# A graph network kernel: adjacency items dealt 12, 8, 8 over three edge passes, ScalarE's edge step moved to the front, item one-hots read in three pieces

## The diff under test

Three things. PLAN now gives the difference pass three items in each group (12 per sixteen steps, before 10), the first attention pass two (8, before 10) and the second two as before; the ring has four buffers in every pass, where the first two had five. ScalarE's body now begins with the exponent or the absolute value of the group, then takes the third item of the group before (if there is one), the copy of the transposed one-hots and the group's first two items; before, the copy and the first item came ahead of it. And VectorE's item one-hots are now 516 and 132 wide, compared against index tables whose rows are held in three pieces with a gap of two elements after each; TensorE reads the first 512 and 128 columns of the result.

```diff
--- before.py
+++ after.py
@@ -45,10 +45,11 @@
 LOW = 10
 T4 = 4
 W4 = T4 * P
+WIDE, NARROW = 3 * 172, 3 * 44
 NW = -(-NT // T4)
 ITEMS = STEPS + NT * (NW - 1)
 CLASSES = NT * NW
-PLAN = {"diff": (0, (3, 2, 3, 2), 5), "att0": (10 * STEPS // PB, (3, 2, 3, 2), 5), "att1": (20 * STEPS // PB, (2, 2, 2, 2), 4)}
+PLAN = {"diff": (0, (3, 3, 3, 3), 4), "att0": (12 * STEPS // PB, (2, 2, 2, 2), 4), "att1": (20 * STEPS // PB, (2, 2, 2, 2), 4)}
 SLOTS = 28 * STEPS // PB
 SPARE = NW * P * NT
 QJ = 7
@@ -130,8 +131,9 @@
         TILE = [sb(f"TILE{o}", [P, STEPS], I32) for o in range(2)]
         IDX = [sb(f"IDX{o}", [P, STEPS], I32) for o in range(2)]
         SCR = sb("SCR", [P, 7296])
-        ITEM = sb("ITEM", [P, 2 * W4 + 5 * (W4 + P) // 2])
-        IOTA512 = sb("IOTA512", [P, W4], F16)
+        ITEM = sb("ITEM", [P, 2 * W4 + 5 * (WIDE + NARROW) // 2])
+        IOTAW = sb("IOTAW", [P, 3, WIDE // 3 + 2], F16)
+        IOTAN = sb("IOTAN", [P, 3, NARROW // 3 + 2], F16)
         IOTA = sb("IOTA", [P, P])
         IDENT = sb("IDENT", [P, P])
         ONES = sb("ONES", [P, P])
@@ -198,8 +200,8 @@
         KEPT = STG[2]
         XS = [Xf[:, at:at + TG * D].rearrange("p (t d) -> p t d", t=TG), ITEM[:, 0:TG * D].rearrange("p (t d) -> p t d", t=TG)]
         assert TG * D <= 2 * W4
-        OHD = ITEM[:, 2 * W4:2 * W4 + 5 * W4 // 2].bitcast(F16).rearrange("p (r w) -> p r w", r=5)
-        OHS1 = ITEM[:, 2 * W4 + 5 * W4 // 2:].bitcast(F16).rearrange("p (r w) -> p r w", r=5)
+        OHD = ITEM[:, 2 * W4:2 * W4 + 5 * WIDE // 2].bitcast(F16).rearrange("p (r w) -> p r w", r=5)
+        OHS1 = ITEM[:, 2 * W4 + 5 * WIDE // 2:].bitcast(F16).rearrange("p (r w) -> p r w", r=5)
         STORE = {"diff": TILE[0][32:33, :], "att0": TILE[1][32:33, :], "att1": TILE[0][64:65, :]}
         XA = Q
         IOTAK, REACHED = ACC[:, 0:ITEMS], ACC[:, ITEMS:2 * ITEMS]
@@ -923,7 +925,7 @@
 
                     pe.wait_ge(ad["built"], i + 1)
                     pe.wait_ge(ad["kept"], i + 1 + restarts)
-                    nc.tensor.matmul(CLASS_SUM[k % 2], OHS1[:, k % ring, :], OHD[:, k % ring, :], start=False, stop=True,
+                    nc.tensor.matmul(CLASS_SUM[k % 2], OHS1[:, k % ring, 0:P], OHD[:, k % ring, 0:W4], start=False, stop=True,
                                      skip_group_check=True).then_inc(ad["summed"], 1)
 
                 def body(it, u):
@@ -1230,8 +1232,8 @@
                                          R[0][:, 0:512], ACT.Copy).then_inc(s["oht"], 1)
 
                 base, per, ring = PLAN[name]
-                before = PASSES.index(name)
-                used = sum(sum(p) // r for _, p, r in [PLAN[k] for k in PASSES[:before]]) * (STEPS // PB)
+                passes = PASSES.index(name)
+                used = sum(sum(p) // r for _, p, r in [PLAN[k] for k in PASSES[:passes]]) * (STEPS // PB)
                 turn = sum(per) // ring
 
                 def item(it, i, k, ring):
@@ -1248,10 +1250,7 @@
 
                 def body(it, u):
                     gi = it * 4 + u
-                    own = items_of(name, it, u)
-                    if exists(gi + 2):
-                        copy(it if u < 2 else it + 1, (u + 2) % 4)
-                    item(it, *own[0])
+                    before = (it, u - 1) if u else (it - 1, 3)
                     wait(act, s, "att", gi + 1)
                     if kind == "att":
                         wait(act, s, "agg", gi - 1)
@@ -1259,11 +1258,16 @@
                             .then_inc(s["ex"], 1)
                     else:
                         nc.scalar.activation(M[:, u % 2, :, 0:D], PROD[:, :, :], ACT.Abs).then_inc(s["msg"], 1)
-                    for each in own[1:]:
+                    if not (isinstance(gi, int) and gi == 0):
+                        for each in items_of(name, *before)[2:]:
+                            item(before[0], *each)
+                    if exists(gi + 2):
+                        copy(it if u < 2 else it + 1, (u + 2) % 4)
+                    for each in items_of(name, it, u)[0:2]:
                         item(it, *each)
 
-                act.wait_ge(ad["opened"], before + 1)
-                if before:
+                act.wait_ge(ad["opened"], passes + 1)
+                if passes:
                     ins = nc.scalar.activation(CLASS_SUM[0], KEPT, ACT.Copy)
                 else:
                     ins = nc.scalar.activation(CLASS_SUM[0].rearrange("p (k w) -> p k w", w=D),
@@ -1272,9 +1276,11 @@
                 copy(0, 0)
                 copy(0, 1)
                 per_group(act, body)
-                if before < 2:
+                for each in items_of(name, GROUPS // 4 - 1, 3)[2:]:
+                    item(GROUPS // 4 - 1, *each)
+                if passes < 2:
                     last = base + sum(per) * STEPS // PB
-                    act.wait_ge(ad["kept"], last + before + 1)
+                    act.wait_ge(ad["kept"], last + passes + 1)
                     act.wait_ge(stored[2], 16 * (used + turn * (STEPS // PB)))
                     nc.scalar.activation(KEPT, CLASS_SUM[0], ACT.Copy)
                 end_phase(act, "act")
@@ -1600,7 +1606,8 @@
             V.tensor_tensor(KEND[:, 0:STEPS], KEND[:, 0:STEPS], IOTAK[:, 0:STEPS], ALU.add).then_inc(ad["ends"], 1)
             V.memset(ONES16C, 1.0)
             c.link(V.tensor_tensor(JCOL, JCOL, STARTS0[:, :], ALU.add))
-            V.tensor_copy(IOTA512[:, :], IOTAK[:, 0:W4])
+            V.tensor_copy(IOTAW[:, :, 0:WIDE // 3], IOTAK[:, 0:WIDE].rearrange("p (a b) -> p a b", a=3))
+            V.tensor_copy(IOTAN[:, :, 0:NARROW // 3], IOTAK[:, 0:NARROW].rearrange("p (a b) -> p a b", a=3))
             c.link(V.tensor_copy(IOTAK16[:, 0:ITEMS], IOTAK))
             V.tensor_scalar(MARKS[0][:, 0:ITEMS], IOTAK16[:, 0:ITEMS], JCOL, None, ALU.is_ge).then_inc(ad["reach"], 1)
             dve.wait_ge(ad["endt"], 1)
@@ -1746,8 +1753,8 @@
                     first = PLAN[name][0] + ring
                     if not isinstance(i, int) or i >= first:
                         dve.wait_ge(ad["summed"], i - (ring - 1))
-                    V.tensor_scalar(OHS1[:, k % ring, :], IOTA512[:, 0:P], LOK[:, bass.ds(i, 1)], None, ALU.is_equal)
-                    V.tensor_scalar(OHD[:, k % ring, :], IOTA512[:, :], DREL[:, bass.ds(i, 1)], None, ALU.is_equal)\
+                    V.tensor_scalar(OHS1[:, k % ring, :].rearrange("p (a b) -> p a b", a=3), IOTAN[:, :, 0:NARROW // 3], LOK[:, bass.ds(i, 1)], None, ALU.is_equal)
+                    V.tensor_scalar(OHD[:, k % ring, :].rearrange("p (a b) -> p a b", a=3), IOTAW[:, :, 0:WIDE // 3], DREL[:, bass.ds(i, 1)], None, ALU.is_equal)\
                         .then_inc(ad["built"], 1)
 
                 def body(it, u):
```

## The program it belongs to

```python
x = x + L0(relu(layernorm(x)))   # h = f @ Wn.T + bn; |h[dst] - h[src]| per edge, summed over edge_index[0]
x = x + L1(relu(layernorm(x)))   # 2 layers of graph attention, 8 heads: exp(q[dst].k[src]) * v[src], summed
x = x + L2(relu(layernorm(x)))   # relu(D^-1/2 A D^-1/2 x @ W + b)
x = x + L3(relu(layernorm(x)))   # sigmoid(gcn(relu(gcn(x, W1)), W2) @ Wd + bd)
```

## Baseline

| what | value |
|---|---|
| median of 3 runs | 7105.87 us (7094.47 to 7110.97) |
| profiled execution | 7118.68 us, span 7116.9 us |
| TensorE busy | 5456.4 us, 77% |
| VectorE busy | 4436.3 us, 62% |
| GpSimd busy | 3117.5 us, 44% |
| ScalarE busy | 2920.9 us, 41% |
| gathers of the first pass | 832, mean 995 ns, from 1169.4 to 2279.9 us |
| gathers of the two attention passes | 1664, mean 999 ns, from 2639.6 to 5371.7 us |
| item one-hot, 512 wide | 1456, mean 371 ns |

### Its profile

One profiled execution on the slowest core, in us unless ns is written; L12 is line 12 of the kernel. 1 busy time (PEld: TensorE's weight loads), 2 busy tenths in 40 slices (PEclk: granted clock), 3 DMA queues, 4 the chain that ended last, 5 costly groups with the idle time before them and its releaser, 6 DMA issues. The chain is left out here.

```text
span 7116.9 us, 123314 instructions
## 1 busy us (share of the span) xinstructions
PE 5456.4 (77%) x28313; PEld 3639.5 (51%) x28314; DVE 4436.3 (62%) x13076; ACT 2920.9 (41%) x5625; POOL 3117.5 (44%) x3096
## 2 busy tenths in 40 slices
PE   7987986777777556666666756666666899999998
PEld 3443444666665544554554545555554444444433
DVE  9999987777776567877777478888885311100000
ACT  2543543777776225555555425555553200000000
POOL 3754753777775016666665017777771000000000
PEclk9999997999999779889887878888887899999999
DMA  1000002555556116666667016666663477777799
GB/s 23 0 3 1 0 21 86 174 171 172 172 172 149 37 64 200 199 199 197 199 196 169 4 56 199 193 192 195 193 193 63 154 288 288 271 288 289 290 423 385
DMA packets 464533, 1168.30 MB, mean 164 GB/s; under 512 B 112062, under 2 KB 175102, under 8 KB 432156
## 3 DMA queue, kind: packets, MB, share of 16 engines
q1 hardware_dynamic: 337228, 892.75, 33.8%
q0 software_dynamic: 124928, 273.12, 16.1%
q10 hardware_dynamic: 2256, 0.89, 0.1%
HBM read 759.86 MB, written 405.30 MB: 164 GB/s over the span
## 5 line engine op out<-in xcount | busy, mean ns | idle before, releaser
L720 POOL DMA_INDIRECT ACC<-tab_kv,STAGE x1664 | 1661.5, 999 | 1430.3 <-DMA STAGE<-IDX 730.6
L1242 ACT ACTIVATE PS<-PS,X 128x512 f32<-128x512 f32 x1456 | 968.5, 665 | 525.2 <-PE PS L926 503.9
L914 PE MATMUL PS<-SCR 128*128 128x137 f32 x3328 | 596.7, 330 | 707.5 <-DVE ACC L1742 691.2
L720 POOL DMA_INDIRECT SCR<-tab_h,STAGE x832 | 827.6, 995 | 346.5 <-issue 274.4
L914 PEld LDWEIGHTS PS<-SCR 128*128 128x128 f32 x3328 | 496.3, 220 | 852.6 <-DVE ACC L1742 798.7
L1742 DVE TENSOR_TENSOR ACC<-ACC,PS 128x137 f32 (+1 forms) x2288 | 747.8, 327 | 247.7 <-PE PS L918 131.6
L1083 PE MATMUL PS<-ACC,Q 128*128 128x512 f32 (+3 forms) x2548 | 844.3, 577 | 49.5 <-DMA ACC<-adj 40.0
L787 PE MATMUL PS<-Q 128*128 128x416 f16 x4160 | 756.8, 340 | 60.9 <-DVE Q L1536 60.9
L896 PEld LDWEIGHTS PS<-Q,SCR 128*128 128x128 f32 x4992 | 712.5, 212 | 171.8 <-issue 146.8
L896 PE MATMUL PS<-Q,SCR 128*128 x4992 | 752.9, 299 | 59.2 <-issue 51.6
L681 POOL DMA_INDIRECT placed<-ACC,X x576 | 606.4, 1053 | 408.2 <-DVE X L1513 219.6
(11 more groups left out here) (297 smaller groups left out, 7481.6 us busy)
## 6 DMA issues: line engine op xcount, KB each, us to landing
ACC<-adj SPq DMA_DIRECT2D x252, 1792.0 KB, 6.8
adj<-X SPq DMA_DIRECT2D x936, 256.0 KB
adj<-ITEM SPq DMA_DIRECT2D x520, 256.0 KB
ACC<-tab_kv,STAGE POOLq DMA_INDIRECT x1664
SCR<-tab_h,STAGE POOLq DMA_INDIRECT x832
tab_kv<-SCR SPq DMA_DIRECT2D x14, 896.0 KB, 4.1
ACC<-adj SPq DMA_DIRECT2D x21, 448.0 KB, 4.1
placed<-ACC,X POOLq DMA_INDIRECT x576, 2.2
```

The costliest lines, as they stand in the source:

```text
L720: nc.gpsimd.indirect_dma_start(G[:, q, j, 0:w], None, table, bass.IndirectOffsetOnAxis(STAGE[:, u, q * S4 + j:q * S4 + j + 1], 0))\
L914: ins = nc.tensor.matmul(dst, oh, M[:, u % 2, j, :], start=True, stop=True)
L1242: nc.scalar.activation(CLASS_SUM[(k + 1) % 2], CLASS_SUM[k % 2], ACT.Copy, scale=KEEP[:, bass.ds(i, 1)])\
```

## Timing with the edit

Change in run time: -1.4%.

The changed kernel took 7008.76 us (median of 4 runs, 6999.71 to 7016.46) against 7107.14 us for the kernel before (7094.47 to 7110.97). The ratio is 0.9864, with a 95% interval of 0.9846 to 0.9882: 98 us faster.

A forecast was written before the change was run, and what follows sets the result against it. The prediction took GpSimd's four gathers per group, and how many get away in a stretch, to set each edge pass's rate. It summed -110 + 25 + 30 = -55 us from 7106, near 7050 us, between 6985 and 7110.

The forecast's parts named there:

- Moving items is the main term, 110 us: First attention pass, given the second one's plan: from 5.93 to about 5.4 us a group over 208 groups, 110 us gone.
- The difference pass pays 25 us: Difference pass, half an item more per group and a ring of four: +0.12 us a group, +25 us.
- the removed wait for the absolute value: Difference pass: TensorE's wait for ScalarE, 0.7 us in every second group, goes and pays for most of the extra half item.
- The order is worth 0.20 us a group in an attention pass: Attention passes: the message product's 0.20 us wait for the exponent, which now comes first, set against the one-hots' cost.
- The one-hots cost 0.15 us an item: VectorE's item one-hots: if the split read halves the rate, 0.15 us more an item, 0.30 per attention group.
- The hope that gathers get shorter: Attention passes: perhaps shorter gathers, set with the exponent's order against the one-hots' cost; no size of its own.
- +30 for order and one-hots in the attention passes: Both attention passes: one-hot cost less the exponent wait and perhaps shorter gathers, net +0.07 us a group in each, +30 us.

## Review

### Why the time came out inside the range, and for another reason than the prediction gave

The change took 98 us off 7107 us (7008.8, ratio 0.9864 with an interval of 0.9846 to 0.9882), where 7050 us was predicted, with a range of 6985 to 7110. The direction and the range held; the sum behind them did not.

**The main cause is the order of ScalarE's work.** With that part alone (exponent or absolute value of a group ahead of the copy of the next one-hots and the item copies) the kernel took 6869.0 us against 7108.3, 239 us less. With the old order put back into the changed kernel, the gain was gone: 7128.2 us against 7116.3 for the kernel before on that chip. The new plan of items and the one-hots in three pieces took back about 140 us of those 239 (6869.0 to 7008.8).

**"Moving items is the main term, 110 us": wrong as the net of the plan, right for the pass it looked at.** Under the old order the first attention pass became 115 us shorter with the new plan (1268.7 to 1153.4 us, one-hots in pieces in both kernels), as forecast. But under the new order only 41 us were left to gain there (1149.5 to 1108.8), since the exponent no longer came late. The first attention pass was slow because ScalarE did the copy of the transposed one-hots and item copies ahead of the exponent, more than because it had ten items: the order alone took 130 us from it (1234.7 to 1105.0). The new order moves both kinds of copy behind the exponent, and no run moved one without the other.

**"The difference pass pays 25 us": the mis-sized term.** It paid 98 us under the old order (1108.9 to 1206.5 us) and 103 us under the new one (1056.1 to 1158.8), both with the one-hots in pieces and about 0.48 us a group for half an item; under the new order with whole one-hots it paid 82 us (1063.2 to 1145.1). The prediction let the removed wait for the absolute value pay for the added item. In fact the removed wait was worth 47 us to that pass by itself (1110.5 to 1063.2), which brought it to the pace of the gathers, and the third item in every group took it off that pace again. So the plan as a whole saved 28 us alone and cost 52 on top of the other two parts (150 us under the kernel before without it, 98 with it).

Under the new order part of that price is TensorE's clock. In the changed kernel, from 1300 to 2000 us, GpSimd stood idle before 30 gathers, once in nearly every four groups, until TensorE had done the sums of an earlier group: 58.3 us in all, where with the old plan and the other two parts it was 4.9. Four of these gathers (start, duration, and in brackets the idle time before), and TensorE before the second and the third (us, busy (count), clock, DMA share, GB/s):

```profile
1518.78 1.17 POOL L722 DMA_INDIRECT SCR<-tab_h,STAGE  x1 [2.85 <-PE PS L920]
...
1540.21 1.18 POOL L722 DMA_INDIRECT SCR<-tab_h,STAGE  x1 [1.25 <-PE PS L920]
...
1563.61 1.18 POOL L722 DMA_INDIRECT SCR<-tab_h,STAGE  x1 [2.84 <-PE PS L920]
...
1586.64 1.18 POOL L722 DMA_INDIRECT SCR<-tab_h,STAGE  x1 [2.83 <-PE PS L920]
```

```profile
1535.00:1539.00 4.00, 3.17 (x24) 1.00 0.44 132
1558.00:1562.00 4.00, 4.00 (x20) 0.57 0.57 178
```

13 of the 30 came after full clock, with 1.22 to 1.25 us of idle time and 21.4 us after the one before; 17 came after a stretch at the lower clock, 13 of them with over 2.8 us, and 23.0 to 23.4 us after the one before (once 44.5 us, two such spans). At 21.4 us for four groups the pass would take some 1114 us by estimate, so of the 103 us some 58 belong to the plan at full clock and some 45 to the clock. The fall comes with the third item and the new order together (1.00 with either alone), and why it comes is open. Under the old order the 98 us came at a clock of 1.00 and in another shape: 111 shorter waits for the sums, 93.1 us in all, none over 1.1.

What the runs do not separate is how much of the plan's price belongs to the third item and how much to the ring of four that came with it. In 700 us of the changed kernel VectorE waited 8.0 us in all for a product to free its one-hot, and ScalarE not at all for a staging buffer to be stored, which speaks against the ring. TensorE waited 102.4 us for the scaled bank copy before an item's product, but it waited 83.2 us for it with the old plan and the other two parts too, where the gathers set the pace, so that wait alone names no cause. No run changed the ring alone.

**"The order is worth 0.20 us a group in an attention pass": too small by a factor of three in the first attention pass.** It was read from one group of the second attention pass, the pass with the fewest items, and from the wait of one instruction. In the first attention pass the trace before has scores ready at 3003.72 us and the exponent at 3005.82, 2.10 us later, and the product 1.16 us idle for it. ScalarE had to run the copy of the transposed one-hots first, which waits for TensorE's transposes, which come behind the sums of the group before, and then an item's copies, which wait for TensorE too. From 3000 to 3600 us ScalarE waited 152.0 us for item products and 86.4 for the transposes, VectorE 60.9 for the exponent, the gathers 89.6 for the buffer that the message product frees, and TensorE 172.3 for VectorE to add the sums. With the order alone 21.8 us were left of the first, 18.1 of the gathers' and 38.5 of TensorE's wait, and none of the second and third. The three passes fell by 47, 130 and 61 us: 0.23, 0.62 and 0.29 us a group. The trace before had that size in the total of the wait, though not in a single group of the calm pass: 60.9 us in 600 is 0.60 us a group in the first attention pass, and 26.5 us in 600 is 0.24 in the second.

**"The one-hots cost 0.15 us an item": right.** The wide one went from 0.347 to 0.472 us (medians from 1300 to 2000 us) and the narrow one from 0.247 to 0.273, together 0.15. In an attention pass of eight items that is 0.30 us a group, and with the other two parts in place the one-hots made each attention pass 47 and 50 us longer, 0.23 and 0.24 us a group. Those passes run at the pace of the gathers without them (5.11 us a group: 0.973 us a gather and 0.3 us behind each, four times) and off it with them (5.33 and 5.35 us), where VectorE was busy 537.2 of 600 us in the first of them, 4.8 us a group, against 526.5 of 600 and 4.5 us a group without the pieces. The hope that gathers get shorter hardly came true: their mean went from 0.999 to 0.992 us in the attention passes with the one-hots changed alone, and even up, from 0.973 to 0.991 us, on top of plan and order. Alone the one-hots made the kernel 45 us slower (7153.1 against 7108.3 us), on top of the other two parts 106 (205 us under the kernel before without them, 98 with them).

**What made the total look right was two errors of opposite sign:** the forecast had -110 for the plan, +25 for its price and +30 for order and one-hots in the attention passes, -55 in all. Taken in the order plan, order, one-hots, the runs say -28, -177 and +106. A plan over-credited by some 57 us and order with one-hots under-credited by 100 us left the forecast 43 us from the measured -98. That the time fell inside the range is luck as far as the sum goes. The shares hang on the order in which the parts are taken: with the order first they are -239 for it, +35 for the plan and +106 for the one-hots.

### What to carry to other kernels

Where an engine works in program order for two chains, the step that another engine waits for goes ahead of work that is only wanted later, above all ahead of work that itself waits for a third engine; look for it as the time between an operand being ready and the short instruction that takes it, in the busiest stage and not in the calmest, and take the total of the wait over a stretch and not one instance. Moving work from a slow stage to a fast one is worth the difference of two prices, and the price in the receiving stage has to be read at the pace that the stage is held to (here the gathers), with nothing left over from a wait that another part of the change removes. When three parts come in one change, measure each: here the best of the eight combinations held one part out of three, the new order alone, 2% faster than all three together.

### What the runs showed of the hardware

The same comparison of 512 or 516 f16 columns runs at two rates, by the shape in which the table is read. From the narrow to the wide one-hot, one piece each, 384 columns more cost 0.100 us (0.247 to 0.347), 3.8 columns per ns; in three pieces with gaps 384 columns more cost 0.199 us (0.273 to 0.472), 1.9 per ns, just half. The Trainium skill has this rule in "VectorE: DVE Perf Modes", section "What auto-detection actually checks": an operation with one source, and both source and destination in SBUF, uses both ports only if the outermost dimensions (those above 1) of source and destination are both even or are equal, and a 16-bit one otherwise goes through one port. The halved rate agrees with it only if the destination, whose three pieces touch, is taken as one run of 516, an even number against three; as three against three the rule would leave both ports in use. No run tried this by itself, nor the gap without the odd count.

With the halved rate the durations also became steady. From 1300 to 2000 us the wide one-hot took 336 to 580 ns in the kernel before and 467 to 476 ns after. What had lengthened some of them before is not shown. The kernel still got slower by it, since the worst cases had been rare: the mean was 371 ns before and 472 ns after.

The granted TensorE clock fell in the difference pass where three items came with the new order (0.96 of full speed from 1300 to 2000 us with either kind of one-hot; from 1514 to 1516 us it was 0.50, which is 1.2 GHz, and from 1518 to 1556 it was 1.00, 2.4 GHz), and stood at 1.00 with three items and the old order, and with ten items and the new order. TensorE's busy time in those 700 us was 552.9, 535.0 and 562.1 us (all three with the one-hots in pieces), so the pass with the lower clock was not the one with the most busy time by that count.

A mean of 0.96 hides what a fall costs where it happens. Four groups of the difference pass took 21.4 us at full clock and 23.0 to 23.4 us with a fall in them, 7 to 9% more, and 17 of the 30 waits of GpSimd for the sums ended such a span with a fall. The idle time of TensorE just before does not tell the two apart: the same item product waited 1.39 us for ScalarE at 1535.47 us, where the clock stayed at 1.00, and at 1557.26 us, where it then fell.
